# Weighted sums of two key tiles in one slot, with rings of six units and three tiles

**Trace summary.** The page is one execution under the profiler, slowest core; times in us unless marked ns, Lnnn a source line. Parts: engine busy times, 40 slices in busy tenths (PEclk is TensorE's granted clock), DMA queues, the critical chain, the costliest instruction groups (busy, mean ns, idle before and its releaser), DMA issues.

```text
span 954.3 us, 15520 instructions
## 1 busy us (share of the span) xinstructions
PE 873.3 (92%) x4656; PEld 539.9 (57%) x4656; DVE 785.0 (82%) x2384; ACT 754.7 (79%) x1875; POOL 139.4 (15%) x115
## 2 busy tenths in 40 slices
PE   4667999999999999999999999999999999989792
PEld 4555656565565656565565656556565656545341
DVE  7566777889898988889898888989888898877855
ACT  4145888888888888888888888888888888899970
POOL 6201010112111110212111111211211021111111
PEclk8788999999999999999999999999999999999997
DMA  4287455462645655263555636164565626264001
GB/s 143 50 109 97 67 79 78 66 80 61 86 80 68 101 78 91 53 85 64 79 90 79 100 58 86 55 87 86 68 100 74 83 58 86 48 89 67 2 24 44
DMA packets 48866, 71.51 MB, mean 75 GB/s; under 512 B 5008, under 2 KB 23440, under 8 KB 48784
## 3 DMA queue, kind: packets, MB, share of 16 engines
q1 hardware_dynamic: 48784, 70.54, 48.0%
HBM read 11.27 MB, written 8.39 MB: 21 GB/s over the span
## 4 chain that ended last, share of the span: by engine, by line
PE 73%; DVE 13%; DMA 4%; ACT 4%; issue 4%; POOL 1%; SPq 1%; DVEq 0%; POOLq 0%
PE ps L313 24%; PE ps L480 11%; PE ps L464 10%; PE ps L467 10%; PE ps L444 10%; PE ps L339 8%; DVE neg_s L772 4%; DVE y L815 2%; ACT neg_s L593 2%; DVE stats L779 2%; DMA k_stack<-stage_lo 1%; DVE yt_lo L719 1%; ACT pt L585 1%; DMA q_stack<-c_rows 1%; DMA beta<-in_L_gnn_ln_beta 1%
## 5 line engine op out<-in xcount | busy, mean ns | idle before, releaser
L593 ACT ACTIVATE neg_s<-neg_s,neg_max 128x512 f32<-128x512 f32 x512 | 368.7, 722 | 66.3 <-DVE neg_max L772 64.8
L772 DVE CUSTOM_DVE_ANT_0 neg_s<-ps,negmask 128x512 f32<-128x512 f32 x512 | 332.5, 686 | 64.0 <-PE ps L444 34.9
L585 ACT ACTIVATE pt<-ps 128x512 f32<-128x512 f32 x512 | 274.1, 590 | 16.9 <-PE ps L467 16.7
L467 PE MATMUL ps<-q_stack,k_stack 98*128 98x512 f32 x512 | 268.9, 583 | 3.3 <-DMA q_stack<-c_rows 3.1
L464 PE MATMUL ps<-negmask_t,ident_b 128*128 128x512 bf16 x512 | 199.4, 389 | 7.2 <-ACT pt L585 7.2
L444 PE MATMUL ps<-k_stack,q_stack 96*128 96x512 f32 x512 | 173.1, 413 | 8.8 <-DVE neg_max L772 5.9
L480 PE MATMUL ps<-pt,v 128*32 128x512 f32 x1024 | 136.2, 604 | 0.0
L444 PEld LDWEIGHTS ps<-k_stack,q_stack 96*128 96x128 f32 x512 | 98.3, 193 | 45.0 <-DVE neg_max L772 17.2
L464 PEld LDWEIGHTS ps<-negmask_t,ident_b 128*128 128x128 bf16 x512 | 49.4, 96 | 118.6 <-issue 86.1
L467 PEld LDWEIGHTS ps<-q_stack,k_stack 98*128 98x128 f32 x512 | 102.6, 200 | 4.4 <-DMA q_stack<-c_rows 3.9
L931 POOL TENSOR_TENSOR xb<-x_raw,bias_g 128x512 f32<-128x512 f32 x31 | 39.9, 1288 | 438.0 <-DMA x_raw<-in_x 438.0
(11 more groups left out here) (94 smaller groups left out, 1401.1 us busy)
## 6 DMA issues: line engine op xcount, KB each, us to landing
q_stack<-stage_hi SPq DMA_DIRECT2D x64, 256.0 KB, 5.9
k_stack<-stage_hi SPq DMA_DIRECT2D x64, 256.0 KB, 8.2
q_stack<-stage_lo SPq DMA_DIRECT2D x32, 256.0 KB, 5.6
k_stack<-stage_lo SPq DMA_DIRECT2D x32, 256.0 KB, 9.8
out<-o SPq DMA_DIRECT2D x16, 512.0 KB, 3.2
x_raw<-in_x SPq DMA_DIRECT2D x31, 256.0 KB, 3.4
pt<-in_adj SPq DMA_DIRECT2D x2, 512.0 KB, 4.1
q_stack<-c_rows SPq DMA_DIRECT2D x64, 8.0 KB, 1.9
```

Of the source, the lines that this page charges most:

```text
L467: nc.tensor.matmul(ps[:, bank, :], k_stack[parity(b)][0:KC, h, m * P:(m + 1) * P], q_stack[parity(b)][0:KC, h, :], start=False, stop=True) ...
L585: nc.scalar.activation(pt[:, u % PT_RING, n, :], ps[:, st_bank(u, n)[0], :], ACT.Exp).then_inc(p_exp, 1)
L593: nc.scalar.activation(neg_s[:, k % MS_RING, :], neg_s[:, k % MS_RING, :], ACT.Exp, bias=neg_max[:, parity(b), col], scale=-1.0, accum_out ...
L772: nc.vector.tensor_tensor_reduce(out=neg_s[:, k % MS_RING, :], in0=ps[:, SA + (k if k < 4 else k + 1 if k < 20 else k + 2) % 2, :], in1=ne ...
```

**Old kernel.**

- median of three runs: 958.35 us (953.47 to 958.81)
- profiled execution, its own time: 956.08 us
- its span: 954.3 us
- TensorE matmuls busy: 873.3 us (92%)
- VectorE busy: 785.0 us (82%)
- ScalarE busy: 754.7 us (79%)
- chain that ended last: TensorE 73%, VectorE 13%, transfers 4%, ScalarE 4%, issue 4%
- mean granted TensorE clock: 0.973 of full speed

**Reference program.**

```python
x = _layernorm(x + _L0_gnn_ref(x, adj, weight, bias))      # norm_adj @ (x @ w) + bias
x = _layernorm(x + _L1_gnn_ref(x, w_qkv, w_proj, b_proj, ln_gamma, ln_beta, adj))
# inside _L1_gnn_ref:
attn = jnp.einsum('bhnd,bhmd->bhnm', q, k) * scale
attn = jnp.where(attn_mask[None, None] == 0, -jnp.inf, attn)
attn = jax.nn.softmax(attn, axis=-1)
o = jnp.einsum('bhnm,bhmd->bhnd', attn, v).transpose(0, 2, 1, 3).reshape(b, n, d)
o = o @ w_proj + b_proj
return o + ln        # ln: layer norm of o with gamma and beta
```

**Patch.** Weighted sums of key tiles n and n+1 are issued together in slots 1, 5, 9 and 13 of the next element's step, in place of one in every odd slot (the first in slot 15 of the element's own step). The ring `pt` of transposed exponentials grows from four units to six, and the ring `neg_s` of masked scores shrinks from four tiles to three. As these no longer divide the units and tiles of an element, ring positions are counted on across elements.

```diff
-    MS_RING, PT_RING = 4, 4
+    MS_RING, PT_RING = 3, 6
...
-                        u = 2 * m + j // 2
+                        u = b * UNITS + g * 2 * T + 2 * m + j // 2
...
                     score_t(*unit_of_slot(i, s))
                     score(i, 2 * s)
                     score(i, 2 * s + 1)
-                    if s % 2 == 1:
-                        n = (s - 15) % 16 // 2
-                        weigh(i if s == 15 else minus(i, 1), n // T, n % T)
+                    if s % 4 == 1:
+                        for n in (s // 2, s // 2 + 1):
+                            weigh(minus(i, 1), n // T, n % T)
...
-                        nc.scalar.activation(pt[:, u % PT_RING, n, :], ps[:, st_bank(u, n)[0], :],
+                        nc.scalar.activation(pt[:, (b * UNITS + u) % PT_RING, n, :], ps[:, st_bank(u, n)[0], :],
                                              ACT.Exp).then_inc(p_exp, 1)
...
-                    nc.scalar.activation(neg_s[:, k % MS_RING, :], neg_s[:, k % MS_RING, :], ACT.Exp, bias=neg_max[:, parity(b), col],
+                    nc.scalar.activation(neg_s[:, (b * TILES + k) % MS_RING, :], neg_s[:, (b * TILES + k) % MS_RING, :], ACT.Exp, bias=neg_max[:, parity(b), col],
...
-                        out=neg_s[:, k % MS_RING, :], in0=ps[:, SA + (k if k < 4 else k + 1 if k < 20 else k + 2) % 2, :],
+                        out=neg_s[:, (b * TILES + k) % MS_RING, :], in0=ps[:, SA + (k if k < 4 else k + 1 if k < 20 else k + 2) % 2, :],
```

**After the run.** Run time stayed within half a per cent, up by 0.45%.

The changed kernel takes 961.03 us (median of 20 runs, 953.32 to 967.29), the kernel before 956.36 us in the same comparison (20 runs, 952.35 to 958.81). The ratio is 1.0045, with a 95% interval from 1.0028 to 1.0063: a little slower. The profiled execution of the changed kernel took 959.19 us, with a span of 957.4 us.

What follows compares the result with a forecast made beforehand. TensorE was taken as the bound in the steady stretch. Pairing was to save 64 x 0.6 = 38 us, about 60% (24 us) given back to stalls behind ScalarE, leaving 14: 944 us, range 926 to 964.

Steps and rivals of the forecast that it cites:

- Faster by 14 us, between 926 and 964 us: Whole kernel: 14 us left of 38 us saved, giving 944 us; chance 0.57 for faster by over 1%.
- TensorE is the bound: slots follow each other on it nearly without gaps: Steady stretch: TensorE bounds; a slot takes 3.97 us with a weighted sum, 2.78 without, so a sum costs 1.19 us.
- 0.6 us saved by each pair: TensorE's weighted sums: filling and draining around narrow matmuls paid once per pair; 64 x 0.6 = 38 us less work.
- Three light slots outrun ScalarE, 60% given back there: Light slots: TensorE's three take 8.34 us, ScalarE needs 8.85; stalls give back about 60%, 24 us.
- The strongest way to a slower end, 974 us by stalls behind ScalarE's copies: Slots 6, 7, 12, 13: 0.85 us stall against 0.6 saved, 16 us over 64; slower by over 1% had chance 0.16.
- The short ring of masked scores costs little, the long ring makes the late release free: Rings: shorter masked-score ring should cost little, as score banks already hold VectorE near ScalarE; longer exponential ring frees delayed release.

**Why the prediction was wrong.**

**The main cause.** An element of 54.66 us has two stretches with different bounds. From the last product of the graph convolution to the next transposes of its normalised result y, 15.6 us, VectorE sets the pace (busy 94%), and TensorE waits for y at the end; in the other 39.0 us TensorE sets it (busy 98%). The change takes sums out of the first stretch, where they were nearly free, and puts six of eight tiles, in place of five, into the second, so that the 1.36 us of TensorE work saved per element bring 0.14 us. The longer wait for y (1.47 us in place of 0.48 us) then makes the granted clock fall more often, and that turns no gain into a loss of 0.45%. From 100 us on, the traces show such falls at turns between elements in the kernels that wait 1.47 us for y (seven in three profiles), and none there where the wait is 0.48 us (three profiles). Two measurements show the two halves. With one pair undone, so that the sum of tile 2 stands ahead of the transposes again, the kernel took 946.06 us, 1.07% faster than the kernel before, and its wait for y is again 0.48 us. With the change as it is and five useless matmuls in the wait, it took 957.24 us, 0.02% over the kernel before with an interval from -0.15% to 0.18%, and the mean clock rose from 0.9634 to 0.9718.

**Faster by 14 us, between 926 and 964 us.** The forecast was 944 us; 961.03 us lies within the range, but on the other side of the kernel before; that it lies inside is owed to the width of the range.

**"TensorE is the bound: slots follow each other on it nearly without gaps."** This is the step that failed. The slots from which it was read lie in the long stretch; the turn between two elements was taken for more of the same. The price of a sum was then multiplied by 64 pairs without asking where each of its tiles stands. The wait for y was there before the change, 0.48 us an element, with a sum of 0.99 us just in front of it: a sign that this sum was free, and that its removal would show as wait. With one pair alone, tile 2 moved from slot 3 to slot 5, the kernel took 971.93 us, 1.65% slower, although by the slots that pair saves TensorE as much as any other.

**0.6 us saved by each pair.** The kind was right, the size was not: a pair costs 2.04 us and two single sums 2.38, so 0.34 us. The prediction took the spread of the eight starts, about 0.4 us, for the time of eight matmuls, and put eight more at 0.5 to 0.6 us; they add 0.85. In the trace the eight start as two fours, each within 0.02 us, and the fours stand 0.43 to 0.45 us apart: the spread of one sum's starts holds one such step, and a second sum adds two. By 0.34 us the 64 pairs are worth 22 us of TensorE work, not 38. The Trainium skill, TensorEngine Tiling (Array Packing), Key Properties, says that a change of tiling mode drains TensorE. The traces agree, as far as starts can tell: the first full-width product stands 0.52 us behind the last four, where fours stand 0.43 apart, and the next product 0.34 us behind it, where later ones stand 0.23 apart; this is paid once a pair.

**Three light slots outrun ScalarE, 60% given back there.** This was wrong. The long stretch of the change has three pairs and their light slots between, and takes 39.13 us; 39.00 us before plus the difference of the sums, 0.17 us, is 39.17. Nothing was lost to ScalarE. The share given back was larger, some 90%, and it went to VectorE's stretch: 1.53 us of sums left it, and it became 0.25 us shorter.

**The strongest way to a slower end, 974 us by stalls behind ScalarE's copies.** The end is on that side, by another way. The clock was no part of the forecast. The Trainium skill, TensorE: Matmul & The Clock Gate, "What's actually happening", says that a clock gate grants the array 1.2 or 2.4 GHz by how busy it has been. The traces agree: the granted clock is 1.0 in the steady slots shown of both kernels, and with one pair alone it fell to a mean of 0.63 over 4.61 us just behind a wait of 1.48 us for y.

**The short ring of masked scores costs little, the long ring makes the late release free.** This was right: with the new rings and single sums the kernel took 956.63 us, ratio 1.0001 (0.9986 to 1.0016).

**What stays open.** The changed kernel has some 16 us more at half clock per run, and there is no trace of one of its longer runs that would tell where they lie. In the trace that there is the last transposes still come 1.4 us before those of the kernel before; the loss stands in the part behind them, 114.39 in place of 109.87 us, with three falls of the clock at 825.64, 863.18 and 900.73 us. With the five useless matmuls ahead of it the same part took 111.16 us without a fall, so of the 4.5 us some 3 go with the falls and some 1.3 with the pairs, by one profile each. The last two of the falls stand behind no wait for y, and kernels with the short wait have such falls there too. With single sums in the last two elements the time was 957.85 us, ratio 1.0013 (0.9990 to 1.0036), which overlaps with the change's own interval; how the time at half clock is shared between the turns and the end is not settled. One turn of the changed kernel's profile was also late by 1.9 us for a transfer of x (VectorE waited 1.65 us for it); with the five matmuls in the wait there were two such turns in the profile, before there was none, and whether the change makes them more frequent was not tried. The clock fell at these three turns as well.

**What to carry to other kernels.**

Cut a pipeline's period into stretches by what ends the waits in each, and price a move by the stretch that the work leaves and the one that it enters: three pairs that leave the last sum ahead of the wait in its place were worth 1.07%, and one pair that moves that sum cost 1.65%. Work just ahead of a wait is a filler; before it is moved, look at what the engine does in the wait then. Where TensorE must wait, its granted clock belongs in the sum, and useless matmuls in the wait can be worth their place.

**What was not expected of the hardware.**

One wait of 1.47 us in an element of 54 us was enough to lower the granted clock. From 100 us to the last turn the profiles show these falls at turns: two in the changed kernel, four with one pair alone and one with single sums in the last two elements, which all wait 1.47 us; none in the kernel before, with the rings alone or with one pair undone, which wait 0.48 us; and none where matmuls fill all but 0.27 us of the 1.47. Turns late by a transfer are left out. The mean clock over the runs goes the same way (0.9716 before, 0.9634 changed, 0.9718 filled), but is no clean measure: with one pair undone it was 0.9688 over four runs, with a fall behind the last transposes. Not every wait brings a fall: with one pair alone it fell once every three elements, 167 us apart, four times, each time for 3.4 us and at a price of 0.6 us, although every element has the same wait.

A pair of narrow sums is not a matter of latency only. Sixteen matmuls of 599 ns take 1.92 us and eight take 1.06 us: they start four at a time within 0.02 us, the next four 0.43 us later. Of a single sum's 1.19 us just 0.34 us is the price of going in and out, and 0.85 us are the two fours.
